# A recurrent block with a channel mix on eight cores: weights in parts, the input projection kept in PSUM, and another order of the gates on TensorE

### What is the reference?

```python
def layer(x):                                  # x: (8, 1024, 256), H = 384 hidden channels
    xn = layernorm(x)
    return x + hawk(xn) + channel_mix(xn)

def hawk(x):
    gate = x @ Wg.T;  u = x @ Wi.T             # (tokens, 384)
    y = causal_conv(u, conv_w, taps=4) + conv_b    # along the tokens, each channel by itself
    ig = sigmoid(y @ lru_Wi.T + lru_bi);  rg = sigmoid(y @ lru_Wg.T + lru_bg)
    alpha = exp(-8 * softplus(lam) * rg)
    xbeta = sqrt(1 - alpha**2 + 1e-6) * ig * y
    h[t] = alpha[t] * h[t-1] + xbeta[t]
    return (gelu(gate) * h) @ Wo.T

def channel_mix(x):                            # restarts its shift every 1024 tokens
    xr = mu_r * x + (1 - mu_r) * x_prev;  xk = mu_k * x + (1 - mu_k) * x_prev
    return sigmoid(xr @ W_r) * (square(relu(xk @ W_k)) @ W_v)
```

### Which lines change?

W_i is rounded and split in its two blocks of input channels, each between the evictions of the transposed input, and the first matmuls of u run ahead of the second half's transposes. ScalarE no longer copies u: the convolution reads it from PSUM, its last three columns go to a small tile, and GpSimd adds what they carry into group B. B's input is normalised by ScalarE with a scale and a shift that GpSimd makes, and B's transposes stand inside the input gate of A. u of B comes ahead of the recurrence gate of A. A's gate lies in psC and psB, and several evictions, roundings and loads change their engine or their place. The exponential that begins softplus goes from ScalarE to GpSimd; for B the Gelu is applied late, to a copy in SBUF. In the last product of B some passes change places, and its last store is issued by ScalarE. All passes of the products remain.

```diff
 xt_psum = [psC, psB, psC]
-u_psum = [psA, psB]
-gate_psum = [psA, psA]
-k_psum = [psC, psB]
-r_psum = [psB, psA]
-ig_psum = [psB, psA]
-rg_psum = [psA, psB]
-v_psum = [psC[:, :, :], psB[:, 0:KD, :]]
+u_psum = psA
+gate_psum = [[psC[:, 0, :], psC[:, 1, :], psB[:, 2, :]], [psB[:, c, :] for c in range(KH)]]
+k_psum = [psC, psA]
+r_psum = psB
+ig_psum = [psA, psB]
+rg_psum = [psB, psA]
+v_psum = [psC[:, :, :], psA[:, 0:KD, :]]
...
-u = sb("u", [P, KH, LEAD + GROUPS * T])
...
     load_weight("W_k")
+    load_weight("W_r")
+    load_weight("lru_Wi")
     sp_eng.wait_ge(u_ready[0], 1)
-    load_weight("W_r")
-    sp_eng.wait_ge(xr_ready, 1)
-    load_weight("lru_Wi")
+    load_x(B, 0)
+    load_x(B, 1)
     sp_eng.wait_ge(k_ready, 1)
     load_weight("lru_Wg")
-    sp_eng.wait_ge(r_ready, 1)
-    load_x(B, 0)
-    load_x(B, 1)
-    sp_eng.wait_ge(gate_ready, 1)
+    load_weight("Wo")
+    sp_eng.wait_ge(ig_ready[0], 1)
     load_weight("W_v")
...
+    def project_u_high(n, k):
         if n == 0:
-            pe.wait_ge(w_hi_ready["Wi"], 1)
+            pe.wait_ge(w_hi_ready["Wi"], k + 1)
+        pe.wait_ge(xt_hi_ready, XT_STEP[n] + k + 1)
+        half_passes(n, w_hi, xt_hi, k, start=(k == 0))
+    def project_u_weight_low(n):
         for k in range(KD):
-            pe.wait_ge(xt_hi_ready, XT_STEP[n] + k + 1)
-            passes(w_hi, xt_hi, k, start=(k == 0))
-        if n == 0:
-            pe.wait_ge(w_lo_ready["Wi"], 1)
-        for k in range(KD):
-            passes(w_lo, xt_hi, k)
+            if n == 0:
+                pe.wait_ge(w_lo_ready["Wi"], k + 1)
+            half_passes(n, w_lo, xt_hi, k)
+    def project_u_low(n):
         pe.wait_ge(xt_lo_ready, n + 1)
         for k in range(KD):
-            passes(w_hi, xt_lo, k, stop=(k == KD - 1))
+            half_passes(n, w_hi, xt_lo, k, stop=(k == KD - 1))
...
-            last = product(gate_psum[g][:, c, :], "Wg", c, xt_hi, xt_lo)
+            last = product(gate_psum[g][c], "Wg", c, xt_hi, xt_lo)
...
     def gate_product_as_y_comes(g, dst, name, ready):
-        def passes(tile, k):
-            for c in range(KH):
+        LATE = KH - 1
+        def passes(tile, k, channels):
+            for c in channels:
                 mm(dst[:, c, :], weight(tile, name, k, c * P, (c + 1) * P), y_hi[:, k, :],
                    start=(tile is w_hi and k == 0))
         if g == A:
             pe.wait_ge(w_hi_ready[name], 1)
-        for k in range(KH - 1):
+            pe.wait_ge(u_tail_ready, 1)
+        for c in range(LATE):
+            pe.wait_ge(conv_tap[0][c], g + 1)
+        for k in range(LATE):
             pe.wait_ge(y_hi_ready[k], g + 1)
-            passes(w_hi, k)
+            passes(w_hi, k, range(LATE))
         if g == A:
             pe.wait_ge(w_lo_ready[name], 1)
-        for k in range(KH - 1):
-            passes(w_lo, k)
-        pe.wait_ge(y_hi_ready[KH - 1], g + 1)
-        passes(w_hi, KH - 1)
-        passes(w_lo, KH - 1)
+        for k in range(LATE):
+            passes(w_lo, k, range(LATE))
+        pe.wait_ge(conv_tap[0][LATE], g + 1)
+        if g == A:
+            pe.wait_ge(u_tail_ready, 2)
+        for k in range(LATE):
+            passes(w_hi, k, [LATE])
+            passes(w_lo, k, [LATE])
+        pe.wait_ge(y_hi_ready[LATE], g + 1)
+        passes(w_hi, LATE, range(KH))
+        passes(w_lo, LATE, range(KH))
+        if g == A:
+            transpose_B()
...
     keep_warm(KEEP_WARM)
+    project_u_high(0, 0)
     transpose_half(1)
-    project_u_half(0)
-    project_u_half(1)
+    project_u_high(0, 1)
+    project_u_weight_low(0)
+    project_u_low(0)
+    project_u_high(1, 0)
+    project_u_high(1, 1)
+    project_u_weight_low(1)
+    project_u_low(1)
     project_k(A)
     project_r(A)
     project_gate(A)
     input_gate(A)
-    transpose_B()
+    project_u_B()
     recurrence_gate(A)
-    project_u_B()
     project_v_A()
...
+    def normalise(chunk, g, tiles):
+        act.wait_ge(shift_ready, chunk - 1)
+        for j in tiles:
+            nc.scalar.activation(xn[:, j, :], x_in[g][:, j, :], ACT.Identity, scale=rstd[:, j:j + 1],
+                                 bias=shift[:, j:j + 1]).then_inc(xn_ready[chunk], 1)
...
+    def begin_y(g, c):
         act.wait_ge(u_ready[c], g + 1)
-        nc.scalar.activation(u[:, c, at:at + T], u_psum[g][:, c, :], ACT.Copy)
         if g == B:
             act.wait_ge(iy_ready, 1)
-        nc.scalar.activation(y[:, c, :], u_psum[g][:, c, :], ACT.Identity,
+        nc.scalar.activation(y[:, c, :], u_psum[:, c, :], ACT.Identity,
                              scale=pcol("conv_w", c * TAPS + HALO), bias=pcol("conv_b", c)
-                             ).then_inc(u_taken[c], 1)
-    def gelu_gate(g):
-        act.wait_ge(gate_ready, g + 1)
-        if g == B:
-            act.wait_ge(w_lo_ready["Wi"], 1)
-            act.wait_ge(w_lo_ready["Wg"], 1)
-        nc.scalar.activation(z[g][:, :, :], gate_psum[g][:, :, :], ACT.Gelu).then_inc(gate_taken, 1)
+                             ).then_inc(y_begun[c], 1)
...
+    def gelu_gate_A():
+        act.wait_ge(gate_ready, 1)
+        nc.scalar.activation(z[A][:, 0:KD, :], psC[:, :, :], ACT.Gelu).then_inc(gate_taken, 1)
+        nc.scalar.activation(z[A][:, KD, :], psB[:, KD, :], ACT.Gelu).then_inc(gate_taken, 1)
+    def take_gate_B():
+        act.wait_ge(gate_ready, 2)
+        act.wait_ge(w_lo_ready["Wi"], KD)
+        act.wait_ge(w_lo_ready["Wg"], 1)
+        nc.scalar.activation(z[B][:, :, :], psB[:, :, :], ACT.Copy).then_inc(gate_taken, 1)
+    def gelu_gate_B():
+        act.wait_ge(gate_taken, 3)
+        nc.scalar.activation(z[B][:, :, :], z[B][:, :, :], ACT.Gelu).then_inc(gelu_ready, 1)
...
     preload_table(ACT.Sqrt, 0)
     deviation(0)
     deviation(1)
-    take_xt_high(0)
-    round_weight("Wi")
-    take_xt(0)
-    take_xt_high(1)
-    take_xt(1)
+    for k in range(KD):
+        take_xt_high(0, k)
+        round_weight_part("Wi", k)
+    take_xt(0, half_tokens[0])
+    for k in range(KD):
+        take_xt_high(1, k)
+    take_xt(1, half_tokens[1])
     round_weight("Wg")
-    preload_table(ACT.Exp, 1)
-    act.wait_ge(minus_lam_ready, 1)
-    nc.scalar.activation(sp[:, 1, :], sp[:, 0, :], ACT.Exp).then_inc(setup_act, 1)
+    preload_table(ACT.Gelu, 1)
     act.wait_ge(p_loaded, 16)
     for c in range(KH):
-        take_u(A, c)
+        begin_y(A, c)
     square_k(A)
     round_weight("lru_Wi")
+    high(A, 0)
+    high(A, 1)
     tanh_receptance(A)
     round_weight("lru_Wg")
-    preload_table(ACT.Gelu, 2)
-    gelu_gate(A)
-    preload_table(ACT.Exp, 3)
+    round_weight("W_k")
+    gelu_gate_A()
+    high(A, 2)
+    round_weight("W_r")
     act.wait_ge(bias_ready, 2)
+    normalise(2, B, range(TT))
+    round_weight("Wo")
+    take_xt_high_B()
     for c in range(KH):
         tanh_input_gate(A, c)
-    take_xt_B()
-    round_weight("Wo")
+    take_xt(2, slice(0, T))
+    for c in range(KH):
+        begin_y(B, c)
+    preload_table(ACT.Exp, 2)
     act.wait_ge(decay_ready, 1)
     for c in range(KH):
         tanh_recurrence_gate(A, c)
         decay(A, c)
     for c in range(KH):
-        take_u(B, c)
-    square_alpha(A)
-    preload_table(ACT.Sqrt, 4)
+        high(B, c)
+    square_alpha_A()
+    preload_table(ACT.Sqrt, 3)
     beta(A, slice(0, KH)).then_inc(beta_ready, 1)
-    preload_table(ACT.Gelu, 5)
-    gelu_gate(B)
-    act.wait_ge(xk_ready, 2)
-    nc.scalar.activation(xt_hi[:, :, :], xk[:, :, :], ACT.Copy).then_inc(xk_hi_ready, 1)
-    act.wait_ge(xr_ready, 2)
-    nc.scalar.activation(xt_lo[:, :, :], xr[:, :, :], ACT.Copy).then_inc(xr_hi_ready, 1)
-    preload_table(ACT.Exp, 6)
+    preload_table(ACT.Exp, 4)
+    take_gate_B()
     act.wait_ge(w_lo_ready["lru_Wi"], 1)
     for c in range(KH):
         tanh_recurrence_gate(B, c)
         decay(B, c)
     act.wait_ge(w_lo_ready["lru_Wg"], 1)
     tanh_input_gate(B, 0)
-    square_alpha(B)
     tanh_input_gate(B, 1)
-    preload_table(ACT.Sqrt, 7)
+    preload_table(ACT.Sqrt, 5)
     for c in range(KH):
         beta(B, slice(c, c + 1)).then_inc(betaB_ready[c], 1)
     square_k(B)
-    preload_table(ACT.Exp, 8)
+    preload_table(ACT.Gelu, 6)
     tanh_input_gate(B, 2)
     tanh_receptance(B)
+    gelu_gate_B()
...
+    def split_xt_B():
+        dve.wait_ge(xt_hi_ready, XT_STEP[2] + 1)
+        V.tensor_tensor(xt_lo[:, :, :], psC[:, :, :], xt_hi[:, :, :].bitcast(F32),
+                        ALU.subtract).then_inc(xt_lo_ready, 1)
...
     def tap(g, n, c):
-        if n == HALO - 1:
-            dve.wait_ge(u_taken[c], g + 1)
+        if n == HALO - 1 and g == A:
+            dve.wait_ge(y_begun[c], 1)
+        elif n == HALO - 1:
+            dve.wait_ge(carried[c], 1)
         else:
             dve.wait_ge(conv_tap[n + 1][c], g + 1)
-        at = LEAD - HALO + g * T + n
-        V.scalar_tensor_tensor(out=y[:, c, :], in0=u[:, c, at:at + T],
-                               scalar=pcol("conv_w", c * TAPS + n), in1=y[:, c, :],
+        late = HALO - n
```

(183 more changed lines are left out.)

156 lines of the change are left out of this document (83 added, 73 removed).

### What did one profiled run look like?

How to read it: one execution, slowest core, us unless ns; L and a number is a source line. 1 busy time by engine, 2 the same in 40 slices (tenths; PEclk the granted TensorE clock), 3 DMA queues, 4 the chain that set the end, 5 groups by cost and what they waited for, 6 DMA issues and landing times.

```text
span 82.3 us, 996 instructions; the slowest of 8 cores (82.0 to 82.3 us)
## 1 busy us (share of the span) xinstructions
PE 76.2 (93%) x334; PEld 58.7 (71%) x334; DVE 71.8 (87%) x114; ACT 61.3 (74%) x85; POOL 15.1 (18%) x38
## 2 busy tenths in 40 slices
PE   2977899999999999999999999999999999999940
PEld 2976897444788888888864788888888874688810
DVE  0177899899999995999999999999999999999830
ACT  6015996979799649997999998999999999144000
POOL 4004007889896600000000000000000000000000
PEclk9999999999999999999999999999999999999999
DMA  0950800476672108960000000000000000000273
GB/s 8 275 163 7 304 14 3 124 215 158 266 201 57 71 0 222 216 244 22 0 0 0 0 8 0 0 0 0 0 0 0 0 0 0 0 0 0 113 269 127
DMA packets 3140, 6.36 MB, mean 77 GB/s; under 512 B 448, under 2 KB 704, under 8 KB 3136
## 3 DMA queue, kind: packets, MB, share of 16 engines
q1 hardware_dynamic: 3136, 6.31, 26.0%
HBM read 5.26 MB, written 1.05 MB: 77 GB/s over the span
## 4 chain that ended last, share of the span: by engine, by line
PE 79%; DVE 9%; DMA 4%; ACT 2%; issue 1%; DVEq 0%
PE psB L314 31%; PE psA L314 28%; PE psC L314 9%; PE psB L508 5%; PE psC L508 5%; DMA x_in<-x 4%; DVE stats L717 2%; DVE xk L767 2%; DVE xt_lo L750 2%; DVE xr L759 1%; PE psC L355 1%; ACT w_hi L557 1%; DVE xn L733 1%; ACT std L562 1%; ACT xt_hi L570 1%
## 5 line engine op out<-in xcount | busy, mean ns | idle before, releaser
L787 DVE SCALAR_TENSOR_TENSOR y<-u,par,y 128x512 f32<-128x512 f32 x18 | 12.6, 745 | 0.3 <-ACT y L590 0.3
L645 ACT ACT_TABLE_LOAD x9 | 11.5, 1283 | 0.9 <-PEq L1017 0.7
L314 PE MATMUL psA<-xt_hi,w_hi 128*128 128x256 f32 (+1 forms) x24 | 7.3, 373 | 0.0
L314 PE MATMUL psA<-y_hi,w_hi 128*128 128x512 f32 x18 | 7.1, 394 | 0.0
L314 PE MATMUL psA<-xt_lo,w_hi 128*128 128x512 f32 (+1 forms) x28 | 7.0, 343 | 0.0
L314 PE MATMUL psA<-y_hi,w_lo 128*128 128x512 f32 x18 | 7.0, 389 | 0.0
L314 PE MATMUL psB<-ident 128*128 128x128 f32 x28 | 5.3, 366 | 1.5 <-POOL minus_half L968 1.5
L314 PE MATMUL psA<-xt_hi,w_lo 128*128 128x256 f32 (+1 forms) x24 | 6.5, 340 | 0.0
L314 PEld LDWEIGHTS psB<-ident 128*128 128x128 f32 x28 | 5.0, 278 | 1.5 <-POOL minus_half L968 1.5
L717 DVE BATCH_NORM_STATS2 stats<-x_in 128x6 f32<-128x256 f32 x8 | 2.9, 414 | 3.0 <-DMA x_in<-x 3.0
L956 POOL TENSOR_SCALAR sp<-sp 128x3 f32<-128x3 f32 x6 | 5.3, 877 | 0.5
(11 more groups left out here) (134 smaller groups left out, 197.6 us busy)
## 6 DMA issues: line engine op xcount, KB each, us to landing
x_in<-x SPq DMA_DIRECT2D x4, 256.0 KB, 3.2
x_in<-x_t SPq DMA_DIRECT2D x2, 512.0 KB, 6.6
z<-weights SPq DMA_DIRECT2D x2, 384.0 KB, 4.3
w_full<-weights SPq DMA_DIRECT2D x3, 256.0 KB, 2.7
out_t<-acc SPq DMA_DIRECT2D x3, 256.0 KB, 2.4
a<-weights SPq DMA_DIRECT2D x1, 576.0 KB, 4.6
hb<-weights SPq DMA_DIRECT2D x1, 576.0 KB, 4.8
w_full<-weights SPq DMA_DIRECT2D x1, 384.0 KB, 4.1
```

The lines of the kernel that those rows point to most:

```text
L314: return nc.tensor.matmul(dst, lhs, rhs, start=start, stop=stop)
L645: nc.scalar.activation(table_probe[:, 1 + n:2 + n], table_probe[:, 0:1], function)
L787: V.scalar_tensor_tensor(out=y[:, c, :], in0=u[:, c, at:at + T], scalar=pcol("conv_w", c * TAPS + n), in1=y[:, c, :], op0=ALU.mult, op1=AL ...
```

### What were the times without the change?

| | before |
|---|---|
| time, median of 3 runs (lowest to highest) | 84.52 us (84.51 to 84.59) |
| span of the profiled execution, slowest core | 82.3 us (cores 82.0 to 82.3) |
| mean granted TensorE clock | 0.992 to 1.000 of full speed |
| TensorE matmul busy | 76.2 us (93%), 334 instructions |
| VectorE busy | 71.8 us (87%), 114 instructions |
| ScalarE busy | 61.3 us (74%), 85 instructions, 9 table loads of 1283 ns |
| GpSimd busy | 15.1 us (18%), 38 instructions |
| chain that ended last | PE 79%, DVE 9%, DMA 4%, ACT 2%, issue 1% |

### What was expected?

The prediction took TensorE's unbroken stretch from the first W_k matmul to the last output matmul as the bound. W_k 1.1 us earlier less 0.3 us for holes gave 0.8 us, so 83.7 us, range 83.0 to 84.4 us.

### Did it help?

New time over old: 0.9931, so faster.

| | before | after |
|---|---|---|
| time, median of 16 runs (lowest to highest) | 84.59 us (84.32 to 85.33) | 84.02 us (83.86 to 84.56) |
| ratio to before, 95% interval | | 0.9931 (0.9913 to 0.995) |
| span of the profiled execution, slowest core | 82.3 us | 82.2 us (cores 81.3 to 82.2) |
| matmul busy, instructions | 76.2 us, 334 | 76.2 us, 334 |
| VectorE / ScalarE / GpSimd busy | 71.8 / 61.3 / 15.1 us | 70.9 / 58.9 / 16.5 us |

The kernel became 0.57 us faster by the medians, as the ratio says too (0.0069 of 84.59 is 0.58 us). The profiled execution of after took 84.2 us and is not one of its fastest.

The account below looks back on a forecast made before the run.

Parts of the forecast that it names:

- the head's gain: Before W_k: earlier u matmuls and xk taken by parts start W_k near 12.8 us, 1.1 us earlier.
- the first half of W_i is rounded: Before u: half a rounding, 0.42 us, opens the first three u matmuls near 7.8 us.
- the filler: Before u: one tile's statistics fill a wait, so the second transposes start near 8.1 instead of 8.5 us.
- holes at B's transposes: Inside A's input gate: last tile about 28.0 us, TensorE about 27.8 us; 0.3 us charged together with B's low part.
- the low part of B's input: At u of B: ready near 31.9 us, TensorE there about 31.7 us; shares the 0.3 us charge.
- The last output product: In the tail: ScalarE and VectorE stay a few tenths of a us ahead, so it moves along.
- the normalisation: Before B's transposes: four normalisations of about 0.35 us, now on ScalarE, after GpSimd's reciprocal root and two small steps.
- GpSimd's root: Before B's normalisation: the reciprocal root on GpSimd takes 1.41 us.
- The strongest way to a slower time: ScalarE's table loads around Tanh beside Gelu, three of 1.28 us, hold u of B and tail: about 85.5 us; slower 0.11.

### Why the prediction held, and where it missed

**The cause of the gain.** TensorE runs without a break from W_k to the end, so the gain is what the head gives less what the rest takes. The head, from the first statistic of x to the end of W_k, takes 13.64 us on every core before, and 12.51 to 13.25 us after, 12.86 us in the mean. With the head put back in the changed kernel, the cores at the full clock had a mean span of 82.53 us, above the 82.16 us of the kernel before; with the head alone changed, on the kernel before, they had 81.57 us. The whole gain is made there.

**The size of the head's gain: met at its best, in part by luck, and too large on the slowest core.** The prediction had W_k start 1.1 us earlier. Counted from the first statistic, it starts 0.90 us earlier on the best core (9.07 instead of 9.97 us). It then takes 0.24 us less (3.43 instead of 3.67 us), since it follows u without a gap, which the prediction did not count: 1.13 us together, so that the agreement with 1.1 us is luck to that extent. The mechanism was the forecast one: the first half of W_i is rounded in 0.51 us (0.42 us was forecast) instead of the whole in 0.84 us, the first u matmuls fill the time before the second transposes, and xk's first part is there when TensorE comes. The figure was for a core on which everything has landed, though, and the kernel is timed by its slowest. There the head's gain was 0.40 us in the profiled execution, and 0.78 us in the mean of the cores.

**The step that missed: the filler was taken as free.** The change puts the statistics of the third tile of x ahead of the first reciprocal on VectorE. The prediction said that one tile's statistics fill a wait. They do where the second half of x has landed; there the move is worth 0.32 us (W_k 9.38 us after the first statistic without it, 9.07 us with it). On cores 0 and 1 of the profiled execution that half came at 5.4 us, VectorE stood 0.79 and 0.71 us in front of it, and the reciprocal, whose root was there at 5.0 us, stood behind. Those two cores started W_k 9.82 and 9.73 us after the first statistic; core 0 was the slowest, and core 1 shared the second place with core 5. With the statistics put back, on none of eight cores did W_k wait for that half. The late half is not the rule: of the 40 cores in the five traces with these statistics ahead, VectorE waited there on 4, for 0.16 to 0.79 us.

**A second bound that the prediction didn't see: the warm-up matmuls.** TensorE is kept busy by matmuls without use until its first transposes. They end at about 6.15 us on many cores. Before, the first transposes could wait for them at no cost: six of the eight cores had them end so late, and the head was 13.64 or 13.65 us on all. After, the chain of cores 3, 4 and 5 goes through them, and their heads take 12.99, 12.84 and 13.00 us instead of the 12.51 us of core 2. In the five traces with these statistics ahead this is the more frequent of the two bounds: the chain of 21 of the 40 cores goes through the warm-up matmuls, and W_k starts there 9.04 to 9.57 us after the first statistic.

**The rest: the size nearly right, the place half right.** The prediction charged 0.3 us for holes at B's transposes and at the low part of B's input. With the head put back and all else changed the rest took 61.96 us instead of 61.61 us, 0.35 us more. That this is near 0.3 us is partly luck, as it is made up otherwise. On core 2 of the changed kernel the input gate, B's transposes inside it, u of B and the recurrence gate take 17.39 us together (4.08, 0.95, 6.24 and 6.12 us), where the same work took 17.20 us before: 0.19 us more. The last output product takes 4.24 instead of 4.09 us. The prediction had it moving along without a loss, as ScalarE was a few tenths of a us ahead; but TensorE comes earlier now, and its weight load for the third part of y_hi waited 0.26 us for ScalarE's rounding (0.26 to 0.29 us by core). No wait for the low part of B's input was seen: on core 2 it was ready at 31.24 us, and TensorE used it from 31.70 us.

Of the normalisation the prediction had the price and the bound wrong. It took VectorE's 0.35 us for one tile; on ScalarE the four tiles took 2.07 us, 0.52 us each. GpSimd's root, priced at 1.41 us, took 1.04 us, and its shift was there 0.44 us before ScalarE began (26.50 and 26.94 us on core 0): ScalarE's own order held the normalisation, not GpSimd. On cores 3 and 5 the transposes waited longer for it (1.35 and 1.42 us instead of 1.03 us), and the rest took 62.19 and 62.30 us. Their chains lead back to the weights of the recurrence gate, issued when W_k ended and landed 6.2 and 6.3 us later, at 22.6 and 22.8 us, with ScalarE waiting 1.12 and 1.19 us in front of their rounding. Whether an earlier load or another place for the normalisation brings this back stays open: with the rounding of W_r moved behind the normalisation, no execution kept the full clock.

**The strongest way to a slower time did not come.** It was that each Tanh beside a Gelu loads another table. The page after has fewer loads:

```profile
L715 ACT ACT_TABLE_LOAD x7 | 9.0, 1283 | 0.8 <-PEq L1137 0.7
```

There were nine before. The price of that way, 85.5 us, was no sum either: three loads of 1.28 us on top of 83.7 us would give 87.5 us. Tanh runs behind the Gelu's load, and Gelu behind Tanh, without a further one; at the end of the kernel one load (66.81 us) serves two Tanh and the Gelu of B. The Trainium skill ("ScalarE: Activation LUTs", section "Table sets: the hidden batching unit") tells to batch calls by the set that holds them, not by function, and names Tanh beside Exp; these rows agree on the batching, and show Tanh beside Gelu as well.

**The sum.** The forecast was 1.1 less 0.3 us, or 0.8 us, and from the 84.52 us known then a time of 83.7 us. The medians give 0.57 us and a time of 84.02 us, inside the range of 83.0 to 84.4 us. In the profiled execution the mean of the cores gives 0.78 less 0.42, or 0.36 us of the way from the first statistic to the last eviction; x landed 0.12 us earlier on these cores than in the execution of before, which is no gain of the change. Of the 0.44 us between 0.8 and 0.36 us, 0.32 us lie in the head and 0.12 us behind it. The mean head is 0.35 us above the best one: 0.19 us of that mean is from the late half of x (cores 0, 1 and 7), 0.16 us from the warm-up matmuls (cores 3, 4 and 5). Over the cores of all 16 runs the mean span is 81.67 us, against 82.16 us for the kernel before in the executions beside the experiments, 0.49 us less. The other 15 executions have no trace, so how much of the 0.23 us between the gain forecast and that of the medians is due to each of these is not shown.

### What carries over to other kernels?

Work put into a wait is free only if its own input is there: an operation that may wait for a DMA, placed ahead of one on the critical path of the same engine, hands that DMA's lateness to the path, on whichever core it is late (0.43 us lost there, against 0.32 us gained elsewhere). With several cores price such a move on the slowest, from the landing times of each core before, and not on a good one. And where one engine is busy without a break to the end, set the start of that stretch and its length side by side, core by core: here the two numbers, 0.78 us less and 0.42 us more, told where the change earned and where it lost. A stretch that starts earlier also meets what used to be ready in time: here the load of lru_Wg and ScalarE's last rounding.

### What did the runs show of the hardware?

The same matmuls didn't always get the same clock. All 8 cores of the changed kernel ran at 0.99 to 1.00 of 2.4 GHz through its 16 runs; in the experiments the granted clock of many cores fell to 0.81 soon after W_k began, as these stretches of core 0 with the head alone changed show (us, length, busy time of each engine with its instructions, granted clock, DMA share, GB/s):

```profile
8.00:12.00 4.00, 4.00 (x36) 4.00 (x35) 3.88 (x8) 3.56 (x7) 1.33 (x3) 1.00 0.44 158
13.00:16.00 3.00, 3.00 (x7) 1.29 (x6) 2.80 (x5) 2.90 (x5) 2.67 (x5) 0.81 0.50 124
```

Eight W_r matmuls took 4.20 instead of 3.43 us then, and the span of the core was 91.7 us. TensorE had been busy without a gap from 8 to 12 us, but so it was on core 0 of the changed kernel from 9 to 13 us, which kept the full clock behind it; what decides stays open. The Trainium skill ("TensorE: Matmul & The Clock Gate", section "Seeing it yourself") has a current limit that takes a die to 13/16 of the clock, or 0.8125, under dense matmuls on three of its cores. The 0.81 agrees with that figure. The 16 runs of the changed kernel, with the same matmuls on all cores and no such fall, don't agree with the condition; nor do executions of the kernel before in which two cores of a die fell and the other two didn't (means of 0.858 on cores 0 and 1, 0.99 or more on the other six).

A change of the activation table cost ScalarE 1.28 us here: on core 0 of the changed kernel the load ran from 11.32 to 12.60 us, and the next instruction, the kernel's own probe of 0.20 us, started 0.02 us behind it.
